# A transformer block with a gated delta rule and a mixture of experts: key-norm scale by reciprocal, value scale rooted for two units at once, row normalisation taken to GpSimd and behind the state's copy, and four row buffers at the end

### What does this kernel compute?

```python
h = layernorm(x) * (1 + ca) + sa
q, k, v = (silu(causal_conv(h @ W, taps)) for each)      # 8 heads of 16
beta    = sigmoid(h @ Wb)
k, q    = k * rsqrt(sum(k*k) + 1e-6), q * rsqrt(sum(q*q) + 1e-6)
# per chunk of 32 tokens, T = (I + strictly lower part of (beta k) k^T)^-1
u = T @ (beta v) ; w = T @ (beta k)
u_new = u - w @ S ; o = q @ S + mask(q k^T) @ u_new ; S = S + k^T @ u_new
o = gates: short FIR of v, long FIR of v, delta rule, v itself ; two RMS norms ; @ Wo
x = x + ga * o
h = layernorm(x) * (1 + cb) + sb
# experts: 16 experts, each takes its 32 best tokens of every sequence
y = (silu(h_sel @ w1) * (h_sel @ w2)) @ w3 * weight
out = x + gb * scatter_add(y)
```

### What does the change do?

In the front:

- The key norm's scale is no longer a Sqrt on ACT and a reciprocal on DVE: DVE adds the epsilon and takes the reciprocal of the sum of squares (`gamma` = 1/(ss + eps)), then multiplies it with `bn`. That is what `gamma` was before (bn/ss).
- The value scale needs one root, bn/norm. It is kept as its square, `w_scale` = gamma*bn, for two units, and ACT takes the Sqrt of both at once, in place, in even steps. `r` becomes product plus `w_tok` in place of product minus it (`bn` is negative and its sign is lost in the root).
- `w_tok` = v times that scale is made one step ahead of its use (unit i+1) instead of four (unit i+4), behind `kg_cm`. So five buffers of v and two of `w_tok` are kept, in place of two and five.
- The root of the row tile's variance goes from ACT (Sqrt) and DVE (reciprocal) to POOL: add, then pow by -0.5, right after the statistics.
- The four `xh` normalisations on ACT move from in front of the heads to behind the state's copy.

At the end: each of the four groups has row buffers of its own (groups 2 and 3 in the gather's and the gated products' buffers, which are free by then). SP loads groups 0 and 1, stores 0 and 1, then loads 2 and 3, and stores 2 and 3, without waiting for a store to land.

```diff
-D_K, D_Q, D_KT, D_W, D_KG, D_T, D_A = 3, 6, 6, 5, 5, 2, 4
+D_K, D_Q, D_KT, D_V, D_W, D_KG, D_T, D_A = 3, 6, 6, 5, 2, 5, 2, 4
...
 # POOL, end of step i
+                n1 = tile(i + 6)
+                if n1 is not None:
+                    need(pool, s["ln_var"], n1)
+                    need(pool, s["ln_ready"], n1 - 1)
+                    need(pool, s["xh_ready"], n1 - 1)
+                    pool.tensor_scalar(rstd, mv[:, :, 1], LN_EPS, None, ALU.add).then_inc(s["ln_eps"], 1)
+                    need(pool, s["ln_eps"], n1)
+                    pool.wait_ge(s["ln_half"], 1)
+                    pool.tensor_tensor(rstd, rstd, minus_half, ALU.pow).then_inc(s["ln_inv"], 1)
...
 # ACT, step i, t = unit(i + 4)
-                    need(act, s["nk_inv"], t - 1)
-                    act.activation(root[:, :, :], sm_tok[t % 2][:, :, 12:14], ACT.Sqrt, bias=g.eps_l2[:, :]).then_inc(s["nk_root"], 1)
-                n = tile(i + 5)
-                if n is not None:
-                    need(act, s["ln_var"], n)
-                    need(act, s["ln_ready"], n - 1)
-                    act.activation(dev[:, :], mv[:, :, 1], ACT.Sqrt, bias=g.eps_ln[:, :]).then_inc(s["ln_root"], 1)
-                if t is not None:
-                    need(act, s["gamma_ready"], t - 1)
-                    act.activation(beta[:, :, :], sm_tok[t % 2][:, :, 10:12], ACT.Tanh, scale=0.5).then_inc(s["beta_ready"], 1)
+                    need(act, s["w_squared"], t - 1)
+                    act.activation(bn[:, :, :], sm_tok[t % 2][:, :, 10:12], ACT.Tanh, scale=0.5).then_inc(s["beta_ready"], 1)
...
+                pair = i // 2 + 1
+                if i % 2 == 0 and 0 <= pair < NCH // 2:
+                    need(act, s["w_squared"], 2 * pair + 1)
+                    act.activation(w_scale[pair % 2][:, :, :, :], w_scale[pair % 2][:, :, :, :], ACT.Sqrt).then_inc(s["w_scaled"], 1)
...
 # the xh block (4 activations, need ln_ready and x_ps) moves from ahead of the heads to behind the state's copy
...
 # DVE, step i
-                    dve.tensor_tensor(r[:, :], ps_r[:, :], w_tok[d % D_W][:, :], ALU.subtract).then_inc(s["r_ready"], 1)
+                    dve.tensor_tensor(r[:, :], ps_r[:, :], w_tok[d % D_W][:, :], ALU.add).then_inc(s["r_ready"], 1)
...
-                    need(dve, s["ln_root"], n)
+                    need(dve, s["ln_inv"], n)
                     need(dve, s["xh_ready"], n - 1)
-                    dve.reciprocal(rstd[:, :], dev[:, :]).then_inc(s["ln_inv"], 1)
-                    need(dve, s["ln_inv"], n)
...
-                    dve.reciprocal(inv[:, :, :], root[:, :, :]).then_inc(s["nk_inv"], 1)
+                    dve.tensor_scalar(gamma[:, :, :], sm_tok[t4 % 2][:, :, 12:14], L2_EPS, None, ALU.add).then_inc(s["inv_step"], 1)
+                    need(dve, s["inv_step"], 2 * t4)
+                    dve.reciprocal(gamma[:, :, :], gamma[:, :, :]).then_inc(s["inv_step"], 1)
                     need(dve, s["beta_ready"], t4)
...
-                    dve.tensor_tensor(bn[:, :, :], bn[:, :, :], inv[:, :, :], ALU.mult).then_inc(s["bn_step"], 1)
...
-                    dve.tensor_tensor(by_head(w_tok[t4 % D_W]), v_of(t4).rearrange("p (n d) -> p n d", d=DH), wide(bn), ALU.mult).then_inc(s["w_ready"], 1)
+                    need(dve, s["w_ready"], t4 - 4)
+                    dve.tensor_tensor(w_scale[t4 // 2 % 2][:, t4 % 2, :, :], gamma[:, :, :], bn[:, :, :], ALU.mult).then_inc(s["w_squared"], 1)
                     need(dve, s["kg_turned"], t4)
                     dve.transpose(kg_cm[t4 % D_KG][:, :], kg_tok[:, :]).then_inc(s["kg_ready"], 1)
+                if t1 is not None:
+                    need(dve, s["w_scaled"], t1 // 2)
+                    need(dve, s["v_turned"], t1)
+                    need(dve, s["r_ready"], t1 - D_W)
+                    dve.tensor_tensor(by_head(w_tok[t1 % D_W]), v_of(t1).rearrange("p (n d) -> p n d", d=DH),
+                                      wide(w_scale[t1 // 2 % 2][:, t1 % 2, :, :]), ALU.mult).then_inc(s["w_ready"], 1)
...
 # experts, SP
+                if n == 2:
+                    need(sp, s["x_turned"], E - 1)
+                if n == 3:
+                    need(sp, s["y_ready"], E - 1)
                 for q in range(NQ):
-                    sp.dma_start(rows[n % 2][:, q, :, :], batch_rows(n, q)).then_inc(rows_in[n % 2], 16)
+                    sp.dma_start(row_of(n, q), batch_rows(n, q)).then_inc(rows_in[n], 16)
...
-            for n in range(NGR):
-                for q in range(NQ):
-                    need(sp, s["sum_added"], NQ * n + q)
-                    sp.dma_start(batch_rows(n, q), rows[n % 2][:, q, :, :]).then_inc(rows_out[n % 2], 16)
-                if n + 2 < NGR:
-                    sp.wait_ge(rows_out[n % 2], 16 * NQ)
-                    load_rows(n + 2)
+            for half in range(2):
+                for n in (2 * half, 2 * half + 1):
+                    load_rows(n)
+                for n in (2 * half, 2 * half + 1):
+                    for q in range(NQ):
+                        need(sp, s["sum_added"], NQ * n + q)
+                        sp.dma_start(batch_rows(n, q), row_of(n, q)).then_inc(s["rows_out"], 16)
```

More of the change, by code:

```diff
@@ L398, in stage_front @@
         st, mv = k.sb("f_st", [P, 4, 6]), k.sb("f_mv", [P, 4, 2])
-        dev, rstd, shift = k.sb("f_dev", [P, 4]), k.sb("f_rstd", [P, 4]), k.sb("f_shift", [P, 4])
+        ln = k.sb("f_ln", [P, 3, 4])
+        minus_half, rstd, shift = (ln[:, n, :] for n in range(3))
         xh = k.sb("f_xh", [P, 4, D])
@@ L408, in stage_front @@
         k_tok = [k.sb(f"f_k_tok{u}", [P, W]) for u in range(D_KT)]
-        v_tok = [k.sb(f"f_v_tok{u}", [P, W]) for u in range(2)]
+        v_tok = [k.sb(f"f_v_tok{u}", [P, W]) for u in range(D_V)]
         short, s_tok = k.sb("f_short", [P, W]), [k.sb(f"f_s_tok{u}", [P, W]) for u in range(2)]
@@ L412, in stage_front @@
         sm_half = [k.sb(f"f_sm_half{u}", [P, NB, 16]) for u in range(2)]
-        root, inv = k.sb("f_root", [P, NB, G2]), k.sb("f_inv", [P, NB, G2])
-        beta, bn, gamma = k.sb("f_beta", [P, NB, G2]), k.sb("f_bn", [P, NB, G2]), k.sb("f_gamma", [P, NB, G2])
+        w_scale = [k.sb(f"f_w_scale{u}", [P, 2, NB, G2]) for u in range(2)]
+        bn, gamma = k.sb("f_bn", [P, NB, G2]), k.sb("f_gamma", [P, NB, G2])
         kg_tok, kg_cm = short, [k.sb(f"f_kg_cm{u}", [P, W]) for u in range(D_KG)]
@@ L450, in v_of, with v_stores @@
         def v_of(t):
-            return g.v0[:, t, :, :].rearrange("p b c -> p (b c)") if t < 4 else v_tok[t % 2][:, :]
+            return g.v0[:, t, :, :].rearrange("p b c -> p (b c)") if t < 4 else v_tok[t % D_V][:, :]
         def half_of(t):
             return g.sm0[:, t, :, :] if t < 4 else sm_half[t % 2][:, :, :]
+        def v_stores(u, before):
+            return len(range(u if u >= 3 else u + D_V, before, D_V))
         fir_bank = lambda f: (ps_r, ps_s)[f % 2]
@@ L507, in _ @@
                     if t >= 3:
[L508 removed]
+                        sp.dma_start(a.v_tok[t], v_of(t)).then_inc(v_out[t % D_V], 16)
                 n = tile(i + 7)
@@ L517, in _ @@
                     sp.wait_ge(sem, 16 * n)
-            for u, n in ((0, 6), (1, 7)):
-                sp.wait_ge(v_out[u], 16 * n)
+            for u in range(D_V):
+                sp.wait_ge(v_out[u], 16 * v_stores(u, NCH))
         @block.gpsimd
@@ L597, in _ @@
                     take_valid(u_tok, u_wide).then_inc(s["u_copied"], 1)
[L598 to L603, removed]
                 if unit(i + 4) is not None:
@@ L632, in _ @@
                     last.then_inc(s["state_ready"], 1)
+                if n is not None:
+                    need(act, s["ln_ready"], n)
+                    need(act, s["x_ps"], n - 1)
+                    for m in range(4):
+                        last = act.activation(xh[:, m, :], x_in[n % 2][:, m, :], ACT.Identity, bias=shift[:, m:m + 1], scale=rstd[:, m:m + 1])
+                    last.then_inc(s["xh_ready"], 1)
                 if i == NCH - 2:
@@ L843, in _ @@
             for i in range(FIRST, NCH):
-                d, t3, t4, t, n, n1 = unit(i), unit(i + 3), unit(i + 4), unit(i + 5), tile(i + 5), tile(i + 6)
+                d, t1, t3, t4, t, n, n1 = unit(i), unit(i + 1), unit(i + 3), unit(i + 4), unit(i + 5), tile(i + 5), tile(i + 6)
                 pair, low = i // 2 + 1, 1 if i % 2 == 0 else 16
@@ L1351, in stage_ffn @@
         w_in, got_in = [k.sem(f"expert_in{u}") for u in range(3)], [k.sem(f"got_in{u}") for u in range(AHEAD)]
-        rows_in, rows_out = [k.sem(f"rows_in{u}") for u in range(2)], [k.sem(f"rows_out{u}") for u in range(2)]
+        rows_in = [k.sem(f"rows_in{n}") for n in range(NGR)]
         block = stack.enter_context(nc.Block())
@@ L1357, in stage_ffn, with row_of @@
         quad = lambda q: slice(32 * q, 32 * q + 32)
+        def row_of(n, q):
+            late = got[q][:, :] if n == 2 else gu[q // 2][:, q % 2, :]
```

(1 more changed line is left out.)

49 lines of the change are left out of this document (23 added, 26 removed).

### What did one profiled run look like?

How to read it: one execution, slowest core, us unless ns; L and a number is a source line. 1 busy time by engine, 2 the same in 40 slices (tenths; PEclk the granted TensorE clock), 3 DMA queues, 4 the chain that set the end, 5 groups by cost and what they waited for, 6 DMA issues and landing times. The chain is left out here.

```text
span 1000.9 us, 43351 instructions
## 1 busy us (share of the span) xinstructions
PE 796.3 (80%) x19441; PEld 502.4 (50%) x19441; DVE 761.2 (76%) x1660; ACT 468.1 (47%) x885; POOL 139.1 (14%) x187
## 2 busy tenths in 40 slices
PE   3888899989989899999956455698987722999981
PEld 2334465545555555555556455554553301666781
DVE  6255999898989898999998825989987646677541
ACT  4587765666566664655521021376756621121000
POOL 2000000000000000000000000011111105777660
PEclk9999999999999999999987676799998775999996
DMA  4300101111110010111000002954535231344557
GB/s 117 74 32 23 34 25 41 37 45 36 41 51 30 25 41 30 34 37 41 26 26 9 21 18 93 298 141 110 139 97 137 60 90 32 111 121 107 95 109 215
DMA packets 96913, 71.25 MB, mean 71 GB/s; under 512 B 18216, under 2 KB 83416, under 8 KB 96728
## 3 DMA queue, kind: packets, MB, share of 16 engines
q1 hardware_dynamic: 88536, 61.40, 21.6%
q0 software_dynamic: 6080, 6.04, 3.6%
q10 hardware_dynamic: 2112, 1.05, 0.4%
HBM read 39.99 MB, written 28.46 MB: 68 GB/s over the span
## 5 line engine op out<-in xcount | busy, mean ns | idle before, releaser
L720 PE MATMUL ps_p<-hT,Wconv 128*128 128x512 f32 x384 | 192.4, 630 | 7.4 <-PEq L114 7.1
L828 DVE TENSOR_TENSOR f_L<-f_L,f_prod 128x60 f32<-128x60 f32 (+14 forms) x240 | 121.2, 505 | 8.3
L825 DVE TENSOR_TENSOR f_prod<-f_L 128x60 f32<-128x60 f32 (+14 forms) x240 | 118.7, 495 | 6.0
L720 PEld LDWEIGHTS ps_p<-hT,Wconv 128*128 128x128 f32 x384 | 69.9, 195 | 79.8 <-issue 74.1
L1395 POOL DMA_INDIRECT got<-xh_dram,slot_row x64 | 61.1, 955 | 50.1 <-DVEq L1534 30.9
L532 POOL COPY f_v_pad<-f_v_pad 128x32 f32<-128x32 f32 x15 | 4.2, 279 | 399.8 <-ACT f_v_pad L621 399.8
L686 PE MATMUL ps_a<-f_TT,f_r 32*32 32x64 f32 x2048 | 40.0, 241 | 20.1 <-DVE f_r L856 11.8
L1479 ACT ACTIVATE act_g<-pe_g 128x512 f32<-128x512 f32 x32 | 17.4, 595 | 81.5 <-PE pe_g L1443 81.5
L686 PEld LDWEIGHTS ps_a<-f_TT,f_r 32*32 32x32 f32 x2048 | 36.8, 123 | 29.8 <-issue 17.7
L1403 POOL DMA_INDIRECT out_dram<-y_slots,slot_row x28 | 44.8, 1599 | 19.5 <-DMA out_dram<-y_slots,slot_row 11.3
L1164 PE MATMUL b_ps_y<-b_v_rest,fir 32*32 32x64 f32 x768 | 42.0, 283 | 4.8 <-DMA b_v_rest<-v_tok_dram 4.8
(11 more groups left out here) (320 smaller groups left out, 1964.1 us busy)
## 6 DMA issues: line engine op xcount, KB each, us to landing
w<-in_L_ffn_w_dram SPq DMA_DIRECT2D x48, 128.0 KB, 2.5
s_tok_dram<-f_s_tok SPq DMA_DIRECT2D x16, 256.0 KB, 2.0
o_tok_dram<-f_o_tok SPq DMA_DIRECT2D x16, 256.0 KB, 2.4
b_s_in<-s_tok_dram SPq DMA_DIRECT2D x16, 256.0 KB, 2.9
b_o_in<-o_tok_dram SPq DMA_DIRECT2D x16, 256.0 KB, 3.2
b_x_in<-_attn_hidden_states_dram SPq DMA_DIRECT2D x64, 64.0 KB, 2.1
out_dram<-b_x SPq DMA_DIRECT2D x64, 64.0 KB, 1.8
xh_dram<-b_xh SPq DMA_DIRECT2D x64, 64.0 KB, 1.8
```

The costliest lines, as they stand in the source:

```text
L720: last = pe.matmul(ps[:, :], g.Wconv[:, which, tap, :], tokens(t, tap), start=(tap == 0), stop=(tap == TAPS - 1))
L825: dve.tensor_tensor(tmp, M[:, :, m + 1:, m:m + 1].broadcast_to([P, 2, rows, cols]), M[:, :, m:m + 1, 0:cols].broadcast_to([P, 2, rows, col ...
L828: dve.tensor_tensor(M[:, :, m + 1:, 0:cols], M[:, :, m + 1:, 0:cols], tmp, ALU.add).then_inc(s["solved"], 1)
```

### How fast was the old version?

| what | us |
|---|---|
| median of 3 runs (1003.83 to 1005.52) | 1004.06 |
| the profiled execution, its own time | 1002.72 |
| its span, first to last instruction | 1000.9 |
| PE busy | 796.3 (80%) |
| DVE busy | 761.2 (76%) |
| ACT busy | 468.1 (47%) |
| POOL busy | 139.1 (14%) |

### What did the forecast say?

DVE is the front's fullest engine but waits for PE and ACT; the end is bound by SP's chained transfers. Fill 1.5, front steps 1.2 and end 4.8 sum to 7.5 us: 1004.06 to 996.6, range 994 to 999 (wider 991 to 1001).

### What happened to the run time?

Run time went down by 0.72%.

The changed kernel took 997.06 us, the median of 19 runs (990.60 to 1003.04); the kernel before, run beside it 19 times, 1003.84 (999.69 to 1012.50). The ratio is 0.9928, 95% interval 0.9907 to 0.9949: faster by 7.2 us, between 5.1 and 9.3. Forecast were 996.6 and 7.5 us faster.

The account below looks back on a forecast made before the run.

Parts of the forecast that it names:

- All three of the signs: Odd steps off half a microsecond; scatter-adds over 5 us apart behind group 1's stores; the end's transfers under 250 GB/s.
- Step -4, 1.5: Fill: 1.82 us of ACT work ahead of the Silu of q goes; PE's product limits the gain to 1.5 us.
- The odd steps, 0.49 in each of three: Steps 3, 5 and -1 to 0: DVE gains 0.68 less 0.19, 0.49 us each, together 1.5; even steps nothing.
- The added instruction, 0.19 in odd steps: DVE's extra add of epsilon per unit: hidden in even steps, costs 0.19 us in odd ones; steps 1 and 9 lose it.
- The value product, nothing: DVE's value product moves from steps -4 to -2 into a wait in steps 12 to 14: free, uncovered 1.8 us.
- ScalarE and POOL, nothing: Front: moved xh (1.63 us) falls in ACT's idle time; POOL's pow (1.04 us) has 9.6 us of cover; neither costs.
- The scatter-adds, 1.2: End: group 1's stores slow the scatter-adds of groups 2 and 3 by 1.2 us, between nothing and 3.7.
- Rival C: End: stores hit the scatter-adds in full, 3.7 us; the end gives 2.3, sum 5.0, time 999.1; chance 0.08.
- The heap, 16.2 to 16.8: From group 2's loads at 979.7 to the end, 4.19 MB of loads and stores take 16.2 to 16.8 us.
- The first working: End by bytes: 12.66 us for 3.15 MB plus 3.5 for 1.05 MB at 300 GB/s; 16.2 us, gain 5.0.
- the second working: End by dependence: rows 6.88 and 3.5, additions 2.4, then 4.0 to the end; 16.8 us, gain 4.4.
- The sum: Whole kernel: 1.5 in the fill, 1.2 in the front's steps, 4.8 at the end; 7.5 us faster, 996.6.

Follow-up runs that it names:

- the two runs: Kernel before with only the row normalisation's root moved to POOL, 0.9992; kernel before with only the key norm and value scale changes, 0.9967.
- front alone: Kernel before with only the front's part of the change, the end as before: 0.9966 (0.9939 to 0.9994), 3.4 us faster.
- The scales alone: Kernel before with key norm by reciprocal, paired value-scale root and later value product; row deviation stays a Sqrt on ACT: 0.9967 (0.9934 to 0.9999).
- The row root alone: Kernel before with only the row normalisation's root moved to POOL; key norm, scales and place of xh as before: 0.9992 (0.9959 to 1.0024).

### Why was the prediction right, point by point?

The time came out within the range, and the two largest terms, step -4 and the end, by the mechanisms that were named. That 7.5 and 7.2 agree to 0.3 us is luck: the interval is 4 us wide, and several terms were off, up and down. All three of the signs that the prediction named against itself appeared, each where a size was off.

- *Step -4, 1.5.* The gain was right, 1.56, and so was its limit: PE is last there, to 0.03 us. ScalarE's part was mis-sized: the working let one load go, and both went, 2.9 us instead of 1.82. PE's limit hides it. That the gain needs both parts is shown by the two runs.
- *The odd steps, 0.49 in each of three.* The mechanism was right, the place in part: the waits at L897 and L948 took 7.1 us. Step 5 at a clock of 0.96 is 32.86 (front alone) against 33.36 and 33.35 with the old code, the half microsecond that was forecast. Step 3 at 0.97 is 32.96 and 33.13 against 33.25, only 0.1 to 0.3. The steps -2 and -1 gave 0.26 and 0.25, while the forecast gave step -2 nothing. The steps -2 to 6 gave 1.4 to 1.9 at equal clock, where 1.3 was the sum. Steps off by other than half a microsecond were one of the signs.
- *The added instruction, 0.19 in odd steps.* Step 9 lost 0.38. Up to L931 it is only 0.08 late; 0.3 arise at the step's end, at L986, where DVE waits 0.33 for its own last result. The scales alone, with the added instruction, lengthen step 9 by 0.08. The row root alone, without it, lengthens step 9 by 0.30, through a wait of 0.22 ahead of another transpose, for which the profile shows no releaser. So the instruction's own price there is about 0.1. Why those waits appear is open.
- *The value product, nothing.* Right. In the steps 12, 13 and 14 it stands ahead of a wait for PE that shrank by its price, from 3.95, 3.76 and 3.76 (L915) to 3.29, 3.16 and 3.16 (L931).
- *ScalarE and POOL, nothing.* Right for the moved `xh` and for the pow, each by a run. The pow's size was 1.04 to 1.38. From the end of the statistics the cover was 7.2 to 9.6 for eleven tiles, so the 9.6 of one step was the most. For the first tile it was 1.5, and DVE waited; another wait hid that.
- *The scatter-adds, 1.2.* 1.0 by the loads' start and 1.3 by the mean of the scatter-adds, but 2.0 in the one interval that group 1's stores meet: 6.2 us in the changed kernel, beyond the 5 named as a sign against the forecast. Its two other intervals over 6 (6.1 and 6.5) stand beside the loads and group 0's stores and are in the kernel before too (6.05 and the 6.07 of the earlier trace rows). All six together took 32.1 against 30.7. Rival C's 3.7 is out.
- *The heap, 16.2 to 16.8.* 16.5 in the mean. Its rate was 244 to 268 GB/s in the six profiles rather than 300, and 249 in the changed kernel, just under the 250 named as a sign. The first working came out even so, since its 12.66 us for the old 3.15 MB are 249 GB/s, and only the added 1.05 MB were put at 300. The chain that the second working followed is not the bound.
- *The sum.* The stages add up to about 8.0 with the steps 0 to 6 at equal clock (9.2 by the table's means); the timed runs say 7.2 (5.1 to 9.3). The stretch from the back's first row sum to the routes, which the change doesn't touch, took 189.9 to 197.1 us in twelve profiles, in six with the whole new front 193.7 and in the two with the old one 191.9. Whether that is chance or a price of the change is not settled: over all runs the mean granted clock of the changed kernel is 0.904, of the kernel before 0.898 to 0.904 in three groups of runs.

### What carries over to other kernels?

A wait that is removed gives only what the next wait leaves: look in the same step for the next product the engine reads, and take the gap to its end as the most there is. Two small functions that keep the same table loads in place are worth almost nothing one by one (0.2 us each here, 1.56 together). Once a last heap of loads and stores is bound by bytes, its order and its semaphores are worth little; what counts is to start it earlier or to have less in it.

### What did the runs show of the hardware?

In the steps 0 to 6 the granted clock differs from execution to execution, and the step's length with it. Three steps of the changed kernel, 2, 3 and 8, as windows (the clock stands third from the end):

```profile
208.98:241.80 32.82, 30.36 (x941) 17.90 (x941) 28.50 (x59) 18.73 (x39) 2.58 (x4) 0.96 0.12 39
241.80:276.57 34.77, 31.27 (x941) 18.38 (x940) 30.62 (x61) 17.18 (x37) 1.91 (x4) 0.90 0.11 38
404.72:433.77 29.05, 27.80 (x935) 17.02 (x935) 27.17 (x52) 15.80 (x31) 0.22 (x1) 1.00 0.10 36
```

At 0.90 step 3 took 34.8 (34.5 in another kernel's step 1); at 1.00 the steps 0, 3 and 5 took 31.4 to 31.9 in the kernels that had it there. These are means over a step: from 273 to 276 us, within step 3, the clock was 0.50, 1.2 of 2.4 GHz. Ahead of that PE had been busy in all 30.1 us of step -1 and in 91 to 93% of the steps 0 to 2. The back part is longer at a lower clock as well, 195.4 us at a mean of 0.80 in one execution and 190.0 at 0.89 in another, but not by the clock alone: the kernel before took 193.0 at 0.89.

Step 7 is 30.7 to 30.8 us in eight profiles and 32.2 to 32.5 in four, at full clock, whichever the kernel. In the long ones PE stops within the weight loads of one product, as here in the kernel before, where 118 of 128 are followed by a pause of 1.70 for which the profile shows no releaser:

```profile
382.03 1.71 PEld L686 LDWEIGHTS ps_a<-f_TT,f_r 32*32 32x32 f32 x118 [0.76 <-issue]
385.44 0.24 PEld L686 LDWEIGHTS ps_a<-f_TT,f_r 32*32 32x32 f32 x10 [1.70 <-issue]
```

What it waits for is not known.
